# A routed unit of nine rows in place of a full unit of sixteen, in a mixture-of-experts kernel

### Which function is being tuned?

```python
w, sel = jax.lax.top_k(softmax(cond_8), 2)        # per row
dense_w = zeros((128, 8)).at[arange(128)[:, None], sel].add(w / w.sum(-1, keepdims=True))
mlp = lambda x, g, u, d: (gelu(x @ g) * (x @ u)) @ d   # 128 -> 512 -> 128
moe = sum(dense_w[:, e, None, None] * mlp(x, *skill[e]) for e in range(8)) + mlp(x, *shared)
x = x + moe
x = x + (x @ W_base.T + b_base + 2.0 * lora(x, cond_8))
```

### What does the change do?

The expert with the most rows gives nine of them to a new unit of kind "n" at the end of the routed units; the number of full and mixed units goes from 16 to 15, and the number of units stays 23. The 15 full units, 7 half units and the one of nine rows have 305 slots (306 allotted) for 312. The new unit works on 288 columns where the replaced one had 512. VectorE has new operations that find the largest expert, shorten its count and its ranks by nine, and put its first nine rows into the new slots.

```diff
-FULL = ((K * B + E * (RH - 1)) // RH - HALF) // 2
+RT, RH, RN = 16, 8, 9
+FULL = ((K * B - RN + E * (RH - 1)) // RH - HALF) // 2
-UNITS = HALF + FULL
-END = RT * FULL + RH * HALF
+UNITS = HALF + FULL + 1
+NINE = RT * FULL + RH * HALF
+END = NINE + RN
...
         def width(kind):
-            return N if kind == "s" else W
+            return RN * S if kind == "n" else N if kind == "s" else W
...
-                    rhs = (x[:, 0, :], x[:, 1, :])
+                    rhs = (x[:, 0, 0:n], x[:, 1, 0:n])
...
-            unit(SH - 1, 0, "f", "f", 2, buf=1)          # TensorE; the same on the other engines
-            unit(SH, 1, "s", "f", 2, t=3)
+            unit(SH - 1, 0, "n", "f", 2, buf=1)
+            unit(SH, 1, "s", "n", 2, t=3)
...
             def count_units():
...
                 dve.wait_ge(counts_done, 1)
+                seen(step(dve.scalar_tensor_tensor(
+                    by_size, length_in, float(E), const_sb[:, C_IOTA:C_IOTA + E], ALU.mult, ALU.subtract)))
+                seen(step(dve.reduce_max(largest[:], by_size, AX.X)))
+                seen(step(dve.tensor_scalar(big[:], by_size, largest[:, 0:1], None, ALU.is_equal)))
+                shorter = step(dve.scalar_tensor_tensor(length, big[:], -float(RN), length_in, ALU.mult, ALU.add))
+                step(dve.scalar_tensor_tensor(rank, big[:], -float(RN), rank_in, ALU.mult, ALU.add))
+                seen(shorter)
...
             def keep_halves():
+                step(dve.tensor_scalar(first_rows[:], rank, 0.0, None, ALU.is_lt))
...
             def number_fulls():
-                step(dve.reduce_sum(start_again, before[:, 1], AX.X))
+                seen(step(dve.reduce_sum(start_again, before[:, 1], AX.X)))
+                step(dve.tensor_scalar(to_nine, start_again, -float(RT), float(END), ALU.mult, ALU.add))
...
             def compare_units():
+                step(dve.tensor_tensor(past[:, UNITS - 1, E - 1:], numbers[0:1, :], big[0:1, :], ALU.mult))
+                step(dve.tensor_tensor(put_nine[:], to_nine, first_rows[:], ALU.mult))
...
             def place_rows():
+                seen(step(dve.tensor_tensor(place, place, put_nine[:], ALU.add)))
...
-            gather(SH - 1, "f", 1, after=SH - 3, its="f")
+            gather(SH - 1, "n", 1, after=SH - 3, its="f")
```

More of the change, by code:

```diff
@@ L47 @@
 HALF = E - 1
-RT, RH = 16, 8
-FULL = ((K * B + E * (RH - 1)) // RH - HALF) // 2
+RT, RH, RN = 16, 8, 9
+FULL = ((K * B - RN + E * (RH - 1)) // RH - HALF) // 2
 STEPS = -(-B // RT)
-UNITS = HALF + FULL
-END = RT * FULL + RH * HALF
+UNITS = HALF + FULL + 1
+NINE = RT * FULL + RH * HALF
+END = NINE + RN
 SLOTS = END + END % 2
@@ L93, in constants @@
     c[:, C_TILE + 1:C_TILE + MIXED:2] = h
-    c[:, C_TILE + MIXED:C_OWN] = np.arange(HALF, FULL)
+    c[:, C_TILE + MIXED:C_OWN - 1] = np.arange(HALF, FULL)
+    c[:, C_OWN - 1] = -1
     return c
@@ L163, in moe_lora_kernel @@
         counts = sb("counts", [P, E])
+        largest = sb("largest", [P, 1])
+        big = sb("big", [P, E])
+        first_rows = sb("first_rows", [P, E])
+        put_nine = sb("put_nine", [P, E])
         odd = sb("odd", [P, E])
@@ L192, in moe_lora_kernel @@
         tri = D[0][:, E * E:2 * E * E].rearrange("p (e f) -> p e f", f=E)
-        numbers = D[0][:, 2 * E * E:2 * E * E + E]
+        numbers, by_size, rank, length, to_nine = (D[0][:, (2 * E + k) * E:(2 * E + k + 1) * E] for k in range(5))
         cond_in, const_in, const_rest_in = sem("cond_in"), sem("const_in"), sem("const_rest_in")
@@ L238, in rows @@
                 return T
-            return RH if kind == "h" else RT
+            return {"h": RH, "n": RN}.get(kind, RT)
         def width(kind):
-            return N if kind == "s" else W
+            return RN * S if kind == "n" else N if kind == "s" else W
         def steps_of(kind):
@@ L258, in number @@
         def number(v, kind):
-            if kind == "f":
+            if kind in ("f", "n"):
                 return v - LATE + HALF + 1
@@ L278, in first_slot @@
                 return (v - FIRST - 1) * RH
+            if kind == "n":
+                return NINE
             return (v - LATE + HALF) * RT
@@ L643, in _ @@
                 unit(v + 1, 1, "f", nxt=True)
-            unit(SH - 1, 0, "f")
+            unit(SH - 1, 0, "n")
             def split_lora():
@@ L648, in split_lora @@
                 act.activation(lora_hi[:], lora_raw[:], ACT.Copy).then_inc(lora_hi_done, 1)
-            unit(SH, 1, between=[(0, split_lora, ())])
+            unit(SH, 1, before="n", between=[(0, split_lora, ())])
             act.wait_ge(bias_in, 16)
@@ L751, in _ @@
                                      ).then_inc(weights_ready, 1)
-            rank, length = HB[:, 0:E], HB[:, E:2 * E]
+            rank_in, length_in = HB[:, 0:E], HB[:, E:2 * E]
             tables = (1, UNITS, E)
@@ L805, in name_experts @@
                 seen(step(dve.tensor_tensor(
-                    past[:, :, E - 1:], own[:], owner[0:1, :].unsqueeze(1).to_broadcast(tables), ALU.mult)))
+                    past[:, 0:UNITS - 1, E - 1:], own[:, 0:UNITS - 1],
+                    owner[0:1, :].unsqueeze(1).to_broadcast((1, UNITS - 1, E)), ALU.mult)))
                 seen(step(dve.reduce_sum(expert_f[:], past[:], AX.X)))
@@ L813, in place_rows @@
                 seen(step(dve.scalar_tensor_tensor(
-                    apart, at_half[:], float(END - RH), at_full, ALU.add, ALU.subtract)))
+                    apart, at_half[:], float(NINE - RH), at_full, ALU.add, ALU.subtract)))
                 seen(step(dve.tensor_tensor(moved[:], in_half[:], apart, ALU.mult)))
                 seen(step(dve.tensor_tensor(place, at_full, moved[:], ALU.add)))
+                seen(step(dve.tensor_tensor(place, place, put_nine[:], ALU.add)))
                 seen(step(dve.tensor_tensor(
@@ L951, in scale_cond @@
                 dve.tensor_scalar(cond_er[:], cond_er[:], LORA_SCALE, None, ALU.mult).then_inc(dve_step, 1)
-            unit(SH - 1, 0, "f", 2, [(1, finish_routed, (SH - 2, 1, "f")), (2, base_product, ()), (3, scale_cond, ())])
+            unit(SH - 1, 0, "n", 2, [(1, finish_routed, (SH - 2, 1, "f")), (2, base_product, ()), (3, scale_cond, ())])
             scaled = count[0] + 1
@@ L959, in split_lora @@
                                   ).then_inc(lora_split, 1)
-            unit(SH, 1, between=[(1, finish_routed, (SH - 1, 0, "f")), (2, split_lora, ())])
+            unit(SH, 1, before="n", between=[(1, finish_routed, (SH - 1, 0, "n")), (2, split_lora, ())])
             seen(scaled)
```

### What did one profiled run look like?

The page is one execution under the profiler, slowest core; times in us unless marked ns, Lnnn a source line. Parts: engine busy times, 40 slices in busy tenths (PEclk is TensorE's granted clock), DMA queues, the critical chain, the costliest instruction groups (busy, mean ns, idle before and its releaser), DMA issues.

```text
span 258.9 us, 5231 instructions
## 1 busy us (share of the span) xinstructions
PE 253.3 (98%) x1226; PEld 211.2 (82%) x1226; DVE 228.9 (88%) x398; ACT 182.4 (70%) x334; POOL 154.8 (60%) x468
## 2 busy tenths in 40 slices
PE   7899999999999999999999999999999999999995
PEld 7678898989898988888888888888888878888874
DVE  4987979898989898989999999999987898989892
ACT  5966768777777777777877768777656566666652
POOL 1886961858585949480765446654300999999000
PEclk9999999999999999999999999999999999999999
DMA  6835033333333333333333312430000001111112
GB/s 209 302 110 172 6 123 122 124 122 123 122 122 122 122 122 122 122 125 124 122 122 123 111 26 106 122 122 1 0 3 0 1 0 44 41 42 41 41 43 81
DMA packets 7186, 23.96 MB, mean 93 GB/s; under 512 B 1152, under 2 KB 1920, under 8 KB 7168
## 3 DMA queue, kind: packets, MB, share of 16 engines
q1 hardware_dynamic: 7024, 23.50, 26.6%
q10 hardware_dynamic: 144, 0.26, 0.4%
HBM read 21.66 MB, written 2.10 MB: 92 GB/s over the span
## 4 chain that ended last, share of the span: by engine, by line
PE 92%; DVE 4%; ACT 1%; issue 1%; ACTq 0%
PE D L350 10%; PE U L350 9%; PE D L351 9%; PE D L352 9%; PE U L351 9%; PE U L352 9%; PE G L351 9%; PE G L350 9%; PE G L352 9%; PE OB L461 2%; PE OB L350 1%; PE OB L352 1%; PE OB L351 1%; DVE U L852 1%; DVE a_lo L838 1%
## 5 line engine op out<-in xcount | busy, mean ns | idle before, releaser
L586 ACT ACTIVATE g<-G 128x512 f32<-128x512 f32 x106 | 63.5, 599 | 46.3 <-PE G L352 27.2
L1079 POOL CAST xg<-x_hl 128x64 fp32r x256 | 70.6, 326 | 33.1 <-issue 33.1
L852 DVE TENSOR_TENSOR g<-g,U 128x512 f32<-128x512 f32 x94 | 64.4, 685 | 15.6 <-PE U L352 10.1
L838 DVE TENSOR_TENSOR a_lo<-g,a_hi 128x512 fp32r<-128x512 f32 x97 | 68.8, 709 | 0.0
L572 ACT ACTIVATE a_hi<-g 128x512 fp32r<-128x512 f32 x97 | 60.5, 624 | 0.7 <-DVE g L983 0.7
L1129 POOL TENSOR_TENSOR w_raw<-y 128x32 f32 x128 | 39.1, 344 | 17.0 <-DVE y L866 17.0
L832 DVE TENSOR_TENSOR w_lo<-w_raw,w_hi 128x512 fp32r<-128x512 f32 x62 | 44.0, 709 | 0.0
L566 ACT ACTIVATE w_hi<-w_raw 128x512 fp32r<-128x512 f32 x69 | 43.0, 623 | 0.0
L350 PE MATMUL D<-a_hi,w_hi 128*128 128x512 f32 (+1 forms) x92 | 33.4, 364 | 0.0
L351 PE MATMUL D<-a_lo,w_hi 128*128 128x512 f32 (+1 forms) x92 | 32.9, 358 | 0.0
L352 PE MATMUL D<-a_hi,w_lo 128*128 128x512 f32 (+1 forms) x92 | 32.8, 357 | 0.0
(11 more groups left out here) (175 smaller groups left out, 501.5 us busy)
## 6 DMA issues: line engine op xcount, KB each, us to landing
w_raw<-skill_w SPq DMA_DIRECT2D x23, 768.0 KB, 4.3
acc<-xT SPq DMA_DIRECT2D x8, 256.0 KB, 5.7
out_dram<-w_raw SPq DMA_DIRECT2D x7, 256.0 KB, 2.0
w_raw<-shared_w SPq DMA_DIRECT2D x2, 256.0 KB, 4.3
w_raw<-shared_w ACTq DMA_DIRECT2D x1, 256.0 KB, 2.7
cond_er<-condT SPq DMA_DIRECT2D x16, 4.0 KB
out_dram<-w_raw SPq DMA_DIRECT2D x2, 128.0 KB, 1.7
const_sb<-const SPq DMA_DIRECT2D x1, 216.0 KB, 6.0
```

The costliest lines, as they stand in the source:

```text
L586: act.activation(g[(ring + j) % NB][:, 0:w], G[j % 2][:, 0:w], ACT.Gelu_apprx_tanh).then_inc(gelu_done, 1)
L838: dve.tensor_tensor(a_lo[a][:, 0:w], U[q % 2][:] if early else g[a][:, 0:w], a_hi[a][:, 0:w].bitcast(f32), ALU.subtract).then_inc(alo_done, 1)
L852: dve.tensor_tensor(U[j % 2][:] if early else g[a][:, 0:w], g[a][:, 0:w], U[j % 2][:, 0:w], ALU.mult).then_inc(mul_done, 1)
L1079: last = pool.tensor_copy(x[:, :, i * S:(i + 1) * S], x_hl[:, :, ds(row[i], S)])
```

### How fast was the old version?

| | us |
|---|---|
| median of 3 runs (260.68 to 260.81) | 260.79 |
| the profiled execution's own time | 260.66 |
| span of that execution | 258.9 |
| PE busy in the span | 253.3 (98%) |
| DVE busy | 228.9 (88%) |
| ACT busy | 182.4 (70%) |
| POOL busy | 154.8 (60%) |
| PE busy in the first 25 us | 22.55 |
| DVE busy from 140 to 180 us | 38.49 of 40 |

### What was predicted before the run?

TensorE was taken to bound the kernel from about 20 us to the end. From 260.8 us, 3.1 us given back by the narrow unit and 1.6 us added at the start made 259.3 us, range 258.5 to 260.2 us.

### What happened to the run time?

The edit saved 0.53% of the run time.

| | before | after |
|---|---|---|
| median of seven runs each, us | 260.81 (260.43 to 261.80) | 259.54 (259.07 to 259.93) |
| ratio, with its 95% interval | | 0.9947 (0.9930 to 0.9965) |
| span of the profiled execution, us | 258.9 | 258.0 |

The account below looks back on a forecast made before the run.

Parts of the forecast that it names:

- The pace of the narrow products: TensorE, new unit: 288-column products start about 0.133 us apart, not 0.227; 36 products give back 3.4 us.
- A wait in the narrow unit: New unit's first steps, with 512-wide VectorE work left: TensorE waits once, about 0.3 us, leaving 3.1 us of gain.
- The price at the start: Ten small operations in VectorE's busy queue, 7.6 to 18 us, cost 1.6 us, nearly all on the path.
- the operations ahead of the unit counts: VectorE's routing arithmetic at the start: four links, 0.9 us with the second subtraction.
- the first low part: VectorE at the start: two operations before it add 0.3 us, after 0.9 us ahead of the unit counts.
- the two comparisons: VectorE's queue at the start: the comparisons add 0.2 us.
- The one operation in placing the rows: VectorE's queue at the start: placing the rows adds 0.2 us.
- The other side: New operations cost 3.2 us, narrow steps at VectorE's pace give back only 2.6: 261.4 us; slower had chance 0.04.
- The additions on GpSimd: Pair additions after the last routed unit: move forward with it, and are not in the chain that ended last.

### Why was the prediction right?

**The main cause.** The time is the difference of two effects that act some 175 us apart. The unit of 288 columns gives back 3.0 us: with the narrow unit alone, its arithmetic left out, the stretch from its first product to the third step behind it takes 9.28 us for 12.24, and the kernel 257.99 us for 260.70 (2.7 us by these medians; the traced execution of it began its routed part 0.5 us late); with the arithmetic in both kernels, nine rows in place of sixteen are worth 2.9 to 3.1 us. The routing arithmetic that makes the narrow unit possible takes back 1.5 us, or 1.9 to 2.0 us where TensorE's clock falls behind the wait that it causes: with the arithmetic alone and the last unit left sixteen rows wide, the kernel took 262.16 us in the one execution with a full clock and 262.61 to 262.68 us in the three others, for 260.70. Together that makes 1.5 us saved with a full clock and 1.0 us with the fall. In the runs beside these the changed kernel's executions lie 1.6 us (259.08 and 259.09) and 1.0 us (259.70 to 259.75) below the median before.

**The pace of the narrow products.** Said: 0.133 us from start to start, 36 products, 3.4 us given back if nothing waits. The trace after has 0.12 to 0.14 us (189.09 to 189.22). Right; no floor shows at 288 columns, and the weight loads of 0.19 us each, started 0.13 us apart beside the products, set none either.

**A wait in the narrow unit.** Said: one wait of about 0.3 us, as VectorE's first steps there still carry wide work, leaving 3.1 us. Measured: 3.4 - 2.96, some 0.4 us, in more than one place. The largest is in the first step: the down product at 189.90 us waits for the low part of the activations (the last operand that it needs from VectorE), a wide one that starts at 189.16 us and ends at 189.84. At the pace of 0.133 us the product would have started at 189.77; the next one follows after 0.34 us, not 0.23, so about 0.24 us is lost there. Right in kind, 0.1 us short.

```profile
189.16 0.68 DVE L859 TENSOR_TENSOR a_lo<-g,a_hi 128x512 fp32r<-128x512 f32 x1
```

**The price at the start.** Said: ten small VectorE operations ahead of low parts that TensorE waits for, 1.6 us, nearly all on the path. With a full clock it was 1.46 us. Term by term: the operations ahead of the unit counts 0.87 us (said 0.9); the first low part 1.13 us later in all (11.64 for 10.51 us; said 1.2); the two comparisons, said to cost 0.2 us, cost nothing. The prediction had read VectorE as never idle from 7.6 to 18 us, but it had waited there for the high part that ScalarE ended at 12.42 us, and the comparisons fell into that gap: the second low part is 1.13 us later again, and starts behind the high part as before (13.56 us).

```profile
12.46 0.69 DVE L838 TENSOR_TENSOR a_lo<-U,a_hi 128x512 fp32r<-128x512 f32 x1
...
13.59 0.69 DVE L859 TENSOR_TENSOR a_lo<-U,a_hi 128x512 fp32r<-128x512 f32 x1
```

The one operation in placing the rows takes 0.2 us (18.96 to 19.17), as said. That makes 1.3 us by the traces. The 1.46 us is one execution, and those of the kernel before scatter over 0.6 us; taken the other way, from the median of the narrow unit alone (257.99, with that late start in its traced execution) to the changed kernel with a full clock (259.08 and 259.09), the price is 1.1 us. So it lies between 1.1 and 1.5 us, and the forecast was somewhat high.

**What the prediction left out.** It had nothing on the clock. TensorE's wait grew from 0.79 us, after which the clock stayed at full level in all nine runs of the kernel before that stood beside the experiments, to 1.90 us, after which it fell to 1.2 GHz in three of seven and three of five executions of the changed kernel. Eight or so products then start 0.43 us apart instead of 0.23, which is 1.6 us. Of this 0.61 to 0.67 us is left in the time (259.70 to 259.75 against 259.08 and 259.09 us), and in the trace VectorE stands 0.76 us for the slowed products, as it does not in the trace with the wait filled. With the arithmetic alone the fall went with 0.45 to 0.52 us. With seven products of no use in the wait, none of five executions lost its clock, at 259.25 us. The fall moved the median of the changed kernel from 259.2 us (its executions with a full clock) to 259.5 in one set of runs, and from 259.1 to 259.7 us in the other. That the forecast of 259.3 us is so near is partly luck: the gain was set some 0.1 us too high and the price 0.1 to 0.5 us too high, which nearly cancel, and the half-kept clock was not in the sum. Why some executions keep their clock is open. Only executions in which it fell were traced of the unfilled kernel, so it is not even shown that the wait was as long in the others.

The Trainium skill, page "TensorE: Matmul & The Clock Gate", section "What's actually happening", says that this clock has two levels, 1.2 and 2.4 GHz, and that it is set by how busy the engine has recently been. The rows agree on the levels, with 0.43 us for 512 columns at the lower one and 0.23 at the upper. The same page's section "Wait — 56ns, not 53.3ns?" gives 426.7 and 215.7 ns for them; the second is less than the 0.227 us measured here (54 products in the 12.24 us of the kernel before), by which the sums above go.

**The other side.** The way to 261.4 us needed operations that cost twice as much because some read PSUM, and narrow steps at VectorE's pace. Neither came: the new operation that reads the counts from PSUM started 0.20 us ahead of the one that needs it (7.64 to 7.84 us), and a pair that reads SBUF alone stands 0.21 us apart (6.83 to 7.04 us). The additions on GpSimd that wait for the last routed unit's result moved forward with it (their start from 200.80 to 199.97 us), as forecast.

### What carries over to other kernels?

Work that becomes smaller at the end of a kernel may be paid for where the plan is made: price the added bookkeeping by its dependent links, in the queue where it stands, and ask which engine waits behind it. Where such a wait makes the busiest engine idle, look at its granted clock behind the wait in several executions, not in one; if it falls there, products of no use in the wait may hold it, as they did here in five executions of five. And run the two halves of a change alone: the sizes of both were hidden in a net of half a per cent.

### What was not expected of the hardware?

- Behind a wait of 1.9 us (1.89 to 1.94 in the three traces that show it) TensorE's granted clock fell to half for about 3.4 us. By its mean clock that happened in six of twelve executions of the changed kernel and in three of four of the kernel with the arithmetic alone. It never did in the thirteen of the two kernels whose traces have a wait of 0.79 us there, nor in the five with the wait filled up to 0.35 us.
- A small VectorE operation (128x8) costs 0.20 us from start to start if it needs the one before (7.64 to 7.84), 0.08 us if not (8.31 to 8.39), though each is 0.17 us long. The Trainium skill, page "VectorE: DVE Perf Modes", section "The DRAIN you can't avoid", has found that a semaphore between operations adds nothing to a chain of copies; in this trace of small operations waiting more than doubles the step.
